# A four-layer graph network: the edge lists of the last two passes

## The edit

The plain passes work on halves of 128 edges: one gather, one one-hot matrix, one product and one running sum each, with a list padded to 880 halves. Stores still hold eight sums, so there are 110 a pass in place of 58. The gather ring is as large as before (32 gathers), there are eight accumulators of 256 columns in place of four, and the slots at which a block is finished are counted twice as wide. The list of halves is made by a new side job of the merge, after the 49 gathers that bring back the scan's rows; it overwrites the unit list in place, so the store and the load of its weights go. Blocks are ordered by their number of halves for all layers, which adds some small steps to the planning of layer 0 and takes some away.

```diff
+HE = 128
+HALVES = 8 * -(-(E // HE + T) // 8)
+HC = -(-HALVES // P)
...
-            BATCH, SUMS, HOTS, ACCS = 8, 16, 8, 4
-            COLLECT, LANDING, GAP = 2, 6, 26
+            BATCH, SUMS, HOTS, ACCS = 8, 16, 16, 8
+            COLLECT, LANDING, GAP = 4, 12, 52
+            ROWS_AT = 2 * RING
...
-                for n in range(2 * UNITS):
-                    p, u = divmod(n, UNITS)
-                    v = n % RING
-                    tab = hidden[p]
-                    if n == UNITS:
+                for n in range(2 * HALVES):
+                    p, u = divmod(n, HALVES)
+                    v = n % ring
+                    if n == HALVES:
                         pool.wait_ge(self.renewed, 16 * T)
-                    if n >= RING:
-                        pool.wait_ge(self.s_pe, n - RING + 1)
-                    for e in range(2):
-                        pool.indirect_dma_start(self.rows[:, v, e, :], None, tab,
-                                                bass.IndirectOffsetOnAxis(unit_src[:, u, e:e + 1], 0)
-                                                ).then_inc(self.landed[v // 2], 16)
+                    if n >= ring and n % 2 == 0:
+                        pool.wait_ge(self.s_pe, (n - ring) // 2 + 1)
+                    pool.indirect_dma_start(self.rows[:, v, :], None, hidden[p], bass.IndirectOffsetOnAxis(index[:, u:u + 1], 0)
+                                            ).then_inc(self.landed[v // 4], 16)
...
+                if n % 2 == 0:
+                    dve.wait_ge(self.s_pe, n // 2 + 1)
+                dve.scalar_tensor_tensor(self.sums[:, at_, :], self.sums[:, (n - 1) % self.SUMS, :], half_keep[u // UC][:, u % UC:u % UC + 1],
+                                         self.acc[:, n % self.ACCS, :], ALU.mult, ALU.add).then_inc(self.s_sum, 1)
...
-                for e in range(2):
-                    mm = pe.matmul(self.acc[:, n % self.ACCS, 0:D], self.hot_of(n)[:, e, :], self.rows[:, v, e, :],
-                                   start=(e == 0), stop=(e == 1))
-                mm.then_inc(self.s_pe, 1)
+                mm = pe.matmul(self.acc[:, n % self.ACCS, :], self.hot_of(n), self.rows[:, v, :], start=True, stop=True)
+                if n % 2:
+                    mm.then_inc(self.s_pe, 1)
...
-            chain.dma(sp, lambda: sp.dma_start(w_kept, unit_w[:, :, :].rearrange("p u e -> p (u e)")))
...
+        def plan_halves(lsb, bank):
+            no = links_wide[:, 0:HC * P]
+            past = same[:, :, :].rearrange("p c e -> p (c e)")[:, 0:HC * P]
...
+            for c in range(HC):
+                idx, to = bass.IndirectOffsetOnAxis(start[:, c:c + 1], 0), slice(c * P, (c + 1) * P)
+                chain.wait(pool)
+                for to_, of in ((got_s[:, :], src_pad), (got_d[:, :], dst_pad), (got[:, 2, :], w_pad)):
+                    pool.indirect_dma_start(to_, None, col(of), idx).then_inc(cut, 16)
+                for _ in range(4):
+                    yield
+                dve.wait_ge(cut, 3 * 16 * (c + 1))
+                yield chain.apart((dve, lambda: dve.tensor_copy(got[:, 0, :], got_s[:, :])),
+                                  (dve, lambda: dve.tensor_copy(got[:, 1, :], got_d[:, :])))
+                yield chain.step(dve, lambda: dve.tensor_scalar(got[:, 1, :], got[:, 1, :], rel0[:, c:c + 1], None, ALU.add))
+                yield chain.step(pe, *[lambda k=k: pe.transpose(bank[:, k * P:(k + 1) * P], got[:, k, :], ident[:, :])
+                                       for k in range(3)])
+                yield chain.apart(*[(dve, lambda k=k, v=v: dve.tensor_copy(by_half(v)[:, to], bank[:, k * P:(k + 1) * P]))
+                                    for k, v in enumerate((unit_src, unit_rel, unit_w))])
...
-        act.dma_start(unit_w[:, :, :].rearrange("p u e -> p (u e)"), w_kept).then_inc(weights_here, 16)
...
-            in_lanes(lanes, merge, 8, return_rows(), 1)
+            def beside_merge():
+                yield from return_rows()
+                yield from plan_halves(lsb, lps("bank_h", [P, 512])[:, :])
+
+            in_lanes(lanes, merge, 8, beside_merge(), 1)
```

More of the change, by code:

```diff
@@ L216, in graph_stack_kernel @@
         merged_x = scratch("merged_x", [NP, D])
-        staged = scratch("staged", [P, (UNITS + 1) * D])
+        staged = scratch("staged", [P, (HALVES + 1) * D])
         x_dram = scratch("x_dram", [NP, D])
@@ L264, in graph_stack_kernel @@
         order_low = sb("order_low", [1, T], I32)
-        last_unit = sb("last_unit", [1, T], I32)
+        last_half = sb("last_half", [1, T], I32)
+        halves_t = sb("halves_t", [P, T])
+        ahead_of = sb("ahead_of", [P, T])
+        own_halves = sb("own_halves", [P, 1])
+        edge_first = sb("edge_first", [P, 1])
+        place = sb("place", [P, 1])
         start_i = sb("start_i", [P, NC], I32)
@@ L304, in graph_stack_kernel @@
                 copies.append(lambda d=d: sp.dma_start(d[NP:ROWS, :], zeros[:, 0:d.shape[1]]))
-            copies.append(lambda: sp.dma_start(staged[:, UNITS * D:(UNITS + 1) * D], zeros[:, 0:D]))
+            copies.append(lambda: sp.dma_start(staged[:, HALVES * D:(HALVES + 1) * D], zeros[:, 0:D]))
             for c in range(2):
@@ L403, in rank_nodes @@
                 parts = lsb("parts", [P, T, 6])
-                rank_f = lsb("rank_f", [P, T])
+                rank_f = key
                 compared, added_up = sem("compared"), sem("added_up")
@@ L1197, in __init__ @@
                 lsb, lps = maker(stack, "sb"), maker(stack, "ps")
-                self.rows = lsb("rows_e", [P, RING, 2, D])
-                self.hot = [v.rearrange("p (u e n) -> p u e n", e=2, n=P)
+                self.rows = lsb("rows_e", [P, self.ROWS_AT, D])
+                self.hot = [v.rearrange("p (u n) -> p u n", n=P)
                             for v in (same[:, :, :].rearrange("p c e -> p (c e)"), links_wide[:, 0:8 * P])]
                 self.sums = lsb("sums_e", [P, self.SUMS, D])
-                self.acc = lps("acc_e", [P, self.ACCS, 512])
+                self.acc = lps("acc_e", [P, self.ACCS, D])
                 self.given = lsb("given_f", [P, 3, 3, D])
@@ L1226, in __init__ @@
                     for j in range(T):
-                        batches = -(-((j + 1) * UNITS // T) // self.BATCH)
-                        self.begins[p * (UNITS + self.GAP) + self.BATCH * batches + self.COLLECT + self.LANDING] = p * T + j
+                        batches = -(-((j + 1) * HALVES // T) // self.BATCH)
+                        self.begins[p * (HALVES + self.GAP) + self.BATCH * batches + self.COLLECT + self.LANDING] = p * T + j
             def by_dve(self, q, k):
@@ L1238, in post_at, with half_at @@
                 return self.begins.get(slot)
-            def unit_at(self, slot):
-                p, u = divmod(slot, UNITS + self.GAP)
-                return p * UNITS + u if 0 <= p < 2 and u < UNITS else None
+            def half_at(self, slot):
+                p, u = divmod(slot, HALVES + self.GAP)
+                return p * HALVES + u if 0 <= p < 2 and u < HALVES else None
             def slots(self):
-                return range(2 * (UNITS + self.GAP))
+                return range(2 * (HALVES + self.GAP))
             def given_value(self, q):
@@ L1252, in pool_program @@
             def pool_program(self):
-                for n in range(2 * UNITS):
-                    p, u = divmod(n, UNITS)
-                    v = n % RING
-                    tab = hidden[p]
-                    if n == UNITS:
-                        pool.wait_ge(self.renewed, 16 * T)
-                    if n >= RING:
-                        pool.wait_ge(self.s_pe, n - RING + 1)
-                    for e in range(2):
-                        pool.indirect_dma_start(self.rows[:, v, e, :], None, tab,
-                                                bass.IndirectOffsetOnAxis(unit_src[:, u, e:e + 1], 0)
-                                                ).then_inc(self.landed[v // 2], 16)
+                index, ring = unit_src[:, :, :].rearrange("p u e -> p (u e)"), self.ROWS_AT
@@ L1268, in hot_of @@
             def hot_of(self, n):
-                return self.hot[n % self.HOTS // 4][:, n % 4, :, :]
+                return self.hot[n % self.HOTS // 8][:, n % 8, :]
             def one_hot(self, n):
-                p, u = divmod(n, UNITS)
-                if n >= self.HOTS:
-                    dve.wait_ge(self.s_pe, n - self.HOTS + 1)
-                for e in range(2):
[L1276 to L1280, removed]
@@ L1281, in one_hot @@
-                last.then_inc(self.s_hot, 1)
+                p, u = divmod(n, HALVES)
+                if n >= self.HOTS and n % 2 == 0:
+                    dve.wait_ge(self.s_pe, (n - self.HOTS) // 2 + 1)
+                rel, w = (v[:, :, :].rearrange("p u e -> p (u e)")[:, u:u + 1] for v in (unit_rel, unit_w))
+                if p == 0:
+                    made = dve.tensor_scalar(self.hot_of(n), iota[:, :], rel, w, ALU.is_equal, ALU.mult)
+                else:
```

(119 more changed lines are left out.)

19 lines of the change are left out of this document (3 added, 16 removed).

## The program it belongs to

```python
...
    def _L2_gnn_ref(embeddings, edge_src, edge_dst, edge_val, W1, b1, W2, b2):
        ego_emb = embeddings @ W1.T + b1
        messages = edge_val[:, None] * embeddings[edge_src]
        neighbor_emb = jax.ops.segment_sum(messages, edge_dst, num_segments=embeddings.shape[0])
        interaction_emb = neighbor_emb * embeddings
        side_emb = (neighbor_emb + interaction_emb) @ W2.T + b2
        out = ego_emb + side_emb
        out = jnp.where(out >= 0, out, LEAKY_SLOPE * out)
        norm = jnp.sqrt(jnp.sum(out * out, axis=1, keepdims=True))
        return out / jnp.maximum(norm, EPS)
...
    def _L3_gnn_ref(x, W, M, edge_src, edge_dst):
        self_term = x @ W
        msg = x @ M
        agg = jax.ops.segment_sum(msg[edge_src], edge_dst, num_segments=x.shape[0])
        return jax.nn.relu(self_term + agg)
...
    h = jnp.maximum(_layernorm(x, axis=-1), 0.0)
    x = x + _L2_gnn_ref(h, src, dst, edge_weight, L2_gnn_W1, L2_gnn_b1, L2_gnn_W2, L2_gnn_b2)
    h = jnp.maximum(_layernorm(x, axis=-1), 0.0)
    x = x + _L3_gnn_ref(h, L3_gnn_W, L3_gnn_M, src, dst)
    return x
```

## Baseline

| | |
|---|---|
| time, median of 3 runs | 7790.14 us (7788.18 to 7800.23) |
| the profiled execution | 7791.36 us, span 7789.4 us |
| granted TensorE clock, mean | 0.862 |
| busy: PE, DVE, ACT, POOL | 68%, 65%, 42%, 57% |
| DMA traffic | 1554.19 MB, mean 200 GB/s |
| software queue (gathers) | 829.97 MB, 36.1% of the engines' span |
| stores of running sums, 1024 KB each | 116, median 4.5 us to landing |
| first and last gather of the plain passes issued | 5357.0 us, 7741.5 us |

### Profiler output for the unedited kernel

How to read it: one execution, slowest core, us unless ns; L and a number is a source line. 1 busy time by engine, 2 the same in 40 slices (tenths; PEclk the granted TensorE clock), 3 DMA queues, 4 the chain that set the end, 5 groups by cost and what they waited for, 6 DMA issues and landing times. The chain is left out here.

```text
span 7789.4 us, 93332 instructions
## 1 busy us (share of the span) xinstructions
PE 5313.0 (68%) x20089; PEld 3414.3 (44%) x20089; DVE 5065.8 (65%) x10805; ACT 3288.2 (42%) x11052; POOL 4469.2 (57%) x4306
## 2 busy tenths in 40 slices
PE   4656688888888545657777774775666665656555
PEld 4623344444444333224444442654444443444444
DVE  7677588888888753569999994664555553333333
ACT  1124466666666423778988894441000000000000
POOL 2150166666666253057777773324777775777775
PEclk9978899999999756779999996997888787888887
DMA  5114488888888663379998996223555556555556
GB/s 197 22 63 110 156 274 278 276 285 278 276 279 280 197 207 117 112 250 321 321 321 316 322 308 167 76 68 107 177 178 180 176 181 126 170 170 165 170 171 134
DMA packets 544576, 1554.19 MB, mean 200 GB/s; under 512 B 135295, under 2 KB 245899, under 8 KB 528650
## 3 DMA queue, kind: packets, MB, share of 16 engines
q0 software_dynamic: 234976, 829.97, 36.1%
q1 hardware_dynamic: 280348, 694.68, 25.2%
q10 hardware_dynamic: 28844, 25.07, 1.0%
HBM read 1183.69 MB, written 593.47 MB: 228 GB/s over the span
## 5 line engine op out<-in xcount | busy, mean ns | idle before, releaser
L1263 POOL DMA_INDIRECT rows_e<-hidden,unit_src x1856 | 1765.5, 951 | 628.5 <-issue 542.9
L618 POOL DMA_INDIRECT rows_e<-table,unit_src x928 | 1071.3, 1154 | 803.9 <-PE acc_e L823 385.8
L1000 POOL DMA_INDIRECT rows_e<-table,unit_src x928 | 1069.1, 1152 | 373.8 <-issue 269.0
L1291 DVE SCALAR_TENSOR_TENSOR sums_e<-sums_e,unit_keep,acc_e 128x256 f32<-128x256 f32 x928 | 444.1, 479 | 1212.1 <-PE acc_e L1372 1209.6
L1372 PE MATMUL acc_e<-rows_e,same 128*128 128x256 f32 x1856 | 707.1, 543 | 666.5 <-DMA rows_e<-hidden,unit_src 651.1
L812 ACT ACTIVATE rows_e<-rows_e 128x64 f32<-128x64 f32 x4640 | 1119.1, 333 | 1.9
L1084 ACT ACTIVATE rows_e<-rows_e 128x64 f32<-128x64 f32 x3712 | 919.9, 333 | 3.8
L1372 PEld LDWEIGHTS acc_e<-rows_e,same 128*128 128x128 f32 x1856 | 487.7, 278 | 845.9 <-DMA rows_e<-hidden,unit_src 708.5
L1416 ACT ACTIVATE turned_f<-turn_f 128x512 f32<-128x512 f32 x98 | 58.5, 597 | 1882.3 <-PE turn_f L1388 1882.3
L823 PE MATMUL acc_e<-rows_e,unit_w 128*128 128x512 f32 (+1 forms) x1856 | 704.9, 526 | 144.7 <-DVE rows_e L805 101.0
L1372 PE MATMUL acc_e<-rows_e,links 128*128 128x256 f32 x1856 | 514.3, 425 | 324.5 <-DMA rows_e<-hidden,unit_src 324.1
(11 more groups left out here) (467 smaller groups left out, 9548.2 us busy)
## 6 DMA issues: line engine op xcount, KB each, us to landing
bc<-bc_rows SPq DMA_DIRECT2D x228, 896.0 KB, 6.6
summed<-sums_e SPq DMA_DIRECT2D x464, 390.0 KB
staged<-sums_e SPq DMA_DIRECT2D x116, 1024.0 KB, 4.5
summed<-sums_e SPq DMA_DIRECT2D x464, 130.5 KB
rows_e<-table,unit_src POOLq DMA_INDIRECT x1856, 5.6
hots<-hot_e SPq DMA_DIRECT2D x116, 256.0 KB, 5.0
hots<-unit_w SPq DMA_DIRECT2D x116, 256.0 KB, 4.9
rows_e<-hidden,unit_src POOLq DMA_INDIRECT x1856, 2.8
```

Of the source, the lines that this page charges most:

```text
L618: pool.indirect_dma_start(self.rows[:, v, e, :], None, table, bass.IndirectOffsetOnAxis(unit_src[:, u, e:e + 1], 0)).then_inc(self.landed[ ...
L1000: pool.indirect_dma_start(self.rows[:, v, e, :], None, self.tab, bass.IndirectOffsetOnAxis(unit_src[:, u, e:e + 1], 0)).then_inc(self.land ...
L1263: pool.indirect_dma_start(self.rows[:, v, e, :], None, tab, bass.IndirectOffsetOnAxis(unit_src[:, u, e:e + 1], 0)).then_inc(self.landed[v ...
L1291: dve.scalar_tensor_tensor(self.sums[:, at_, :], self.sums[:, (n - 1) % self.SUMS, :], unit_keep[:, u:u + 1], self.acc[:, n % self.ACCS, 0 ...
```

## Forecast, written ahead of the run

The prediction took GpSimd's issue of gathers to bound both plain passes. Its terms, -120 us for fewer gathers, -20 us for padding and +20 us for the merge, summed to -120 us: 7670 us, range 7635 to 7715 us.

## Timing with the edit

Change in run time: -1.5%.

| | before | after |
|---|---|---|
| time, median | 7789.16 us (7786.2 to 7800.23, 4 runs) | 7676.01 us (7667.28 to 7677.76, 4 runs) |
| ratio | | 0.985, 95% interval 0.9833 to 0.9867 |
| profiled execution, span | 7789.4 us | 7675.8 us |
| gathers of the plain passes | 1856 | 1760 |
| stores of running sums, 1024 KB each | 116, 4.5 us to landing | 220, 4.7 us to landing |

The gathers of the plain passes in the trace of after answer to the earlier trace rows. The first line has durations in ns (min, median, max) and the first and last start in us; under it stands what ended GpSimd's idle time (us, times).

A forecast was written before the change was run, and what follows sets the result against it.

The forecast's parts named there:

- 1.25 us a gather, 96 fewer, 120 us: Plain passes: GpSimd issues 880 gathers a pass instead of 928, saving 96 x 1.25 = 120 us on the path.
- Padding, 48 gathers a pass become 28, worth 20 us beyond their number: Ends of both plain passes: less padding before the last gather lands, 10 us off each, 20 us.
- VectorE off the path at 1.0 us a half: Plain passes: VectorE's sums, one-hot matrices and block finishing need some 1.0 us a half, against 1.25 us a gather.
- the strongest rival of the prediction: Plain passes: VectorE, waiting for TensorE, needs 1.4 us a half, 264 us more, about 7930 us; slower had chance 0.05.
- Stores nearly doubled, absorbed by the ring: Plain passes: stores of sums nearly double and gathers land later, but the ring of 32 gathers holds 40 us.
- The merge 20 us longer: Merge: 21 gathers for the new list cost GpSimd 27 us, copies and transposes some 20 us; net 20 us longer.
- The load of the weights, 5.2 us, goes: Merge: the load of the weights, waited for 5.2 us, disappears with the change.
- Layer 0 within 5 us: Layer 0: its time was expected to stay within 5 us of the kernel before.

## Review

### Why the prediction was right, and what was behind it

The change took the kernel from 7789 us to 7676 us, where 7670 us was forecast. **The main cause is that GpSimd issues 96 fewer gathers, one every 1.25 us, on the path that sets the end.** With the gathers of the changed kernel put back from 880 to 928 a pass, and all else of the change kept, it took 7877 us, slower than before the change. Those put back were all padding, which costs more than its issue (below). With no padding in the old loops and 2 such gathers a pass in the new ones, the new loops took 7576 us and the old ones 7608 us: 32 us for 48 fewer gathers, no more than their count is worth. The finer grain of the loops shows no gain of its own.

- **1.25 us a gather, 96 fewer, 120 us: right.** The median is 946 ns and the issue 0.30 us in both traces, and without the turn between the passes (GpSimd's wait until the first pass is stored) the gathers' stretch shrank by 118.4 us. By the counts of these inputs (440 units, 854 halves), 44 of the 96 are padding and 52 are second halves of units that begin past the end of their block's edges. The Trainium skill, "DMA: Bandwidth & Descriptors", section "Latency and other measured facts", gives about 1 us before the first byte of a transfer that GpSimd issues, and calls it the overhead of emission there. The trace is close to that, with 946 ns of GpSimd's time for each gather of 128 rows.

- **Padding, 48 gathers a pass become 28, worth 20 us beyond their number: right in size, and without its reason.** The change leaves 26 (880 less 854), and the turn and the end are 8.7 and 7.7 us shorter, 16.4 us. What the prediction did not see is why they land late: all 128 rows of such a gather are the same row. With the padding pointed at 128 different rows the changed kernel took 7640 us, 36 us less, and the longest landing at the turn fell from 21.9 us to 5.5 us. That makes the padding the dearer kind: the kernel before with its 96 padding gathers left out took 7608 us, 185 us less, 1.93 us each. In that run the turn and the end were 23.9 and 20.3 us; in the changed kernel with spread padding they were 29.6 and 22.5 us, 7.9 us longer for the new loops, which no run explains. So same-row padding cost 58.8 us at these two places before the change and 34.5 us after it, and of the 24.3 us between them 16.4 us are left.

- **VectorE off the path at 1.0 us a half: right.** From 6000 to 6500 us the durations of its instructions add up to 396 us beside 387 gathers, 1.02 us a half; they overlap, and by the view by stretches it was busy 605 us while 715 gathers went out, 0.85 us a half. With nearly every one-hot matrix made twice, 87% busy in the first pass, the kernel took 7677.6 us. So the strongest rival of the prediction, 1.4 us a half and about 7930 us, had no footing. VectorE's idle time before its sums says the same: 251 us in 600 us before the change, 157 us in 500 us after it.

- **Stores nearly doubled, absorbed by the ring: right.** With 220 stores in place of 116 the median landing of a gather went from 2.8 us to 3.0 us, and the gathers were issued at the same pace. GpSimd's 101 waits for the ring to come free (72 before) last 0.30 us each, as long as the issue gap whose place they take.

- **The merge 20 us longer: mis-sized, it was 11 us.** The term named 27 us of GpSimd for 21 gathers, 20 us of copies and transposes and the load of 5.2 us that goes, and took 20 us net without saying how they add up. The 21 gathers took GpSimd 23.4 us and 4.2 us of issue, as forecast, and it waited 26.3 us for VectorE ahead of them. From the first gather of the scan's rows (y_all) to the first plain gather the merge took 542.4 us before and 553.4 us after. Other traces give 543.4 us for the old merge and 553.4 to 557.4 us in four more for the new one, so 10 to 15 us is firm. GpSimd waited 178.3 us for VectorE in its steps of the layer norms in place of 219.9 us, so it may be that part of the new gathers fell into time in which it had nothing to do. No run shows that this is why the cost came out smaller.

- **The load of the weights, 5.2 us, goes: wrong.** VectorE waited at the same instruction for the next load, 7.3 us. A wait for a group of loads is named after the last of them; taking one out passes the wait to the one behind it.

- **Layer 0 within 5 us: open.** The scan's rows began to come back at 4824.8 us in place of 4814.6 us. But five traces of the new code up to there (one with the extra index list made at the start) gave 4802.1 to 4824.8 us, and two of the old 4808.9 and 4814.6 us. A cost under the 20 us or so by which one code differs from itself can't be read from these.

Added up from the two traces, 118.4 us came off with the gathers' number and 16.4 us at the turn and the end; 11.0 us came on in the merge and 10.2 us ahead of it: 113.6 us, the whole difference of the spans. The forecast had 120, 20, 20 and nothing. That it came within 6 us is partly luck, as the merge was 9 us too dear in it and the start 10 us too early, and the merge's start differs by 20 us between runs of the same code. What carried it was the one term of 120 us.

### What to carry to other kernels

Where one engine issues gathers at a fixed price, count them, real and padding apart, before anything else: here the old loops with exact lengths (7608 us) beat the new loops with a safe length (7676 us), and both together gave 7576 us. These exact lengths belong to these inputs; a safe bound has to stay unless the count can be known when the kernel is built, but its padding need not all read one row, which costs one more index list and gave back 36 us. Before a fear of a second engine shapes a forecast, read its idle time before the instruction in question: it was large here, and making nearly every one-hot matrix twice on that engine left the median time where it was (7677.6 us against 7676.0 us).

### What the runs showed of the hardware that was not expected

Gathers whose 128 rows of 1 KB are the same row of DRAM are served slower than GpSimd can issue them: behind 26 such gathers in a row, at the turn between the passes, the longest landing was 21.9 us, and with 26 of different rows 5.5 us, at the same pace of issue. One repeated row and the rows 0 to 127 are all that was tried.

They hold up other transfers too. Behind 74 of them, stores of 1 MB landed up to 30.6 us after their issue, with a median of 5.8 us in the last 240 us, and VectorE stood 70.9 us waiting to write the sums anew. Behind 26 of them the longest landing of such a store was 22.0 us, and with the padding spread over 128 rows it was 6.4 us over both passes. The Trainium skill, "DMA: Bandwidth & Descriptors", section "Issuing engines are not separate DMA queues", says that transfers started by different engines run on the same 16 DMA engines and interleave; by that rule the stores of SyncE share the engines with GpSimd's gathers, and the traces agree, with 22.0 us against 6.4 us for the same stores when only the gathers' rows differ.

In the middle of the first pass the pace of issue did not depend on the load: 715 gathers in 900 us at a DMA share of 0.57 and at 0.69, with VectorE at 52%, 67% and (712 gathers) 87% busy.
